# Eight-layer attention network on 8 cores: first loads and values reordered, splits read from PSUM, GpSimd held before the last normalisation

### What is the reference?

```python
# L0: three residual blocks; 16 heads of 64
x = attention(ln(x), ln(x)) + x            # phase 0, "self"
x = attention(ln(x), ctx) + x              # phase 1, "cross"
u, gate = split(ln(x) @ ff_Wp + ff_bp)
x = (u * gelu(gate)) @ ff_Wo + ff_bo + x   # phase 2, "ff", hidden 1024
# L1: 8 heads of 256, masked, normalised after the sum
out = attention(x, ctx, mask) @ Wo + x
x = (out - mean(out)) * rsqrt(var(out) + EPS) * gamma + beta   # phase 3, "l1"
# L2: x + attention(ln(x), ctx)            # phase 4, "cross"
# L3: as L0                                # phases 5 self, 6 cross, 7 ff

def attention(x, ctx, Wq, Wk, Wv, Wo, bo):
    q, k, v = x @ Wq, ctx @ Wk, ctx @ Wv
    attn = softmax(q @ k.T * scale)        # for each head
    return (attn @ v) @ Wo + bo
```

### What was edited?

- Loads: the context's two transfers are issued after the sixth unit instead of after the fourth; hidden biases, bias rows (each broadcast to 128 partitions) and mask after the eighth unit instead of the sixth.
- Start: ScalarE splits `x` before it rounds the second unit, and rounds units up to the fifth before the first step; VectorE splits `x` before its low parts and makes the whole low part of the second unit (GpSimd none of it).
- Phase 0: the first two value products go to steps 1 and 2, from the place before step 0 and step 0.
- The affine part of the split of `x` is written in place in PSUM and split from there (`hTf` is gone); the context's split writes `cS` from PSUM directly; the end of the L1 layer works in place in `psM`.
- In self and cross phases GpSimd waits at step 8 for VectorE's last normalisation of that phase before it goes on with low parts.
- Newton steps take `tensor_scalar` with two scalars from SBUF in place of `scalar_tensor_tensor`; the last one writes to PSUM, and `Z` is made by `scalar_tensor_tensor` with that PSUM column broadcast.

The core of the diff (declarations and semaphore bookkeeping left out):

```diff
-VALUE_STEPS = {0: (1, 0), 4: (0, 1), 6: (1, 1)}
+def value_steps(ph):
+    return {1: (0, 0), 2: (1, 0), 4: (0, 1), 6: (1, 1)} if ph == 0 else {0: (1, 0), 4: (0, 1), 6: (1, 1)}
...
 def pool_cols(i):
     step = SPLIT_STEP[i]
-    if i < 2:
-        return UNIT // 2
-    if i == 4:
-        return 0
-    return UNIT
+    return UNIT // 2 if i == 0 else 0 if i in (1, 4) else UNIT
...
+        rsqrt_psum = psS[1][:, 1, 0:B]
...
             def others(i):
-                if i == 3:
+                if i == RAWS - 1:
                     cs = t["ctx_768"].rearrange("b p n -> p b n")
...
-                if i == RAWS - 1:
+                if i == SLOTS - 1:
                     sp.dma_start(hid_cols[:, :, :], t["hidden_bias_columns"]).then_inc(hidden_bias_loaded, 16)
...
                         normalise(ph, s - 2)
+                    if kind in (SELF, CROSS) and s == PAIRS:
+                        pool.wait_ge(p_ready, quad(ph, PAIRS - 1) + 1)
                     low_parts(STEP_BASE[ph] + s - 1)
...
                 of = psS[1][:, 0, 0:GT]
-                if KIND[ph] == L1:
-                    ins = act.activation(hTf[:, 1, :], of, ACT.Copy)
-                else:
-                    ins = act.activation(hTf[:, 1, :], of, ACT.Identity, scale=norm_cols[:, ph, 0, 1:2],
-                                         bias=norm_cols[:, ph, 1, 1:2])
-                ins.then_inc(h_affine["act"], 1)
-                act.wait_ge(h_affine["act"], ph + 1)
-                act.activation(hTh[:, 1, :], hTf[:, 1, :], ACT.Copy).then_inc(h_hi["act"], 1)
+                if KIND[ph] != L1:
+                    act.activation(of, of, ACT.Identity, scale=norm_cols[:, ph, 0, 1:2],
+                                   bias=norm_cols[:, ph, 1, 1:2]).then_inc(h_affine["act"], 1)
+                    act.wait_ge(h_affine["act"], ph + 1 - (ph > L1PH))
+                act.activation(hTh[:, 1, :], of, ACT.Copy).then_inc(h_hi["act"], 1)
...
                 act.activation(cTh[:, :, :], psG[n % 2][:, :].rearrange("p (c n) -> p c n", c=2), ACT.Copy).then_inc(c_hi, 1)
+                act.activation(cS[0:DB, :], psG[n % 2][0:DB, GT:2 * GT], ACT.Copy).then_inc(c_hi, 1)
...
-                if KIND[ph] == SELF:
+                if KIND[ph] == SELF and ph:
                     drain_v(ph, 0, 0, USE_AT[("V", ph, 0, 0)])
-                round_units(base)
+                if ph:
+                    round_units(base)
...
             round_units(-3)
-            round_units(-2)
             act.wait_ge(ident_ready, 2)
             act.wait_ge(norms_loaded, 16)
             split_x(0)
+            round_units(-2)
             round_units(-1)
+            round_units(0)
...
-                        done[b] = link(dve.scalar_tensor_tensor(newton_u[:, k, b:b + 1], y, var_eps[:, b:b + 1], y,
-                                                                ALU.mult, ALU.mult))
+                        done[b] = link(dve.tensor_scalar(newton_u[:, k, b:b + 1], y, y, var_eps[:, b:b + 1],
+                                                         ALU.mult, ALU.mult))
                     for b in range(B):
                         dve.wait_ge(ln_step, done[b])
-                        done[b] = link(dve.scalar_tensor_tensor(newton_y[:, k + 1, b:b + 1], newton_u[:, k, b:b + 1],
-                                                                -3.0 * NEWTON_C[k] ** 2, newton_y[:, k, b:b + 1],
-                                                                ALU.add, ALU.mult))
+                        to = last[:, b:b + 1] if k == 2 else newton_y[:, k + 1, b:b + 1]
+                        done[b] = link(dve.tensor_scalar(to, newton_u[:, k, b:b + 1], -3.0 * NEWTON_C[k] ** 2,
+                                                         newton_y[:, k, b:b + 1], ALU.add, ALU.mult))
...
-                return dve.tensor_scalar(to[:, b, :], of[:, b, :], moments[:, b, 0:1], newton_y[:, 3, b:b + 1],
-                                         ALU.subtract, ALU.mult)
+                return dve.scalar_tensor_tensor(to[:, b, :], of[:, b, :], moments[:, b, 0:1],
+                                                rsqrt_psum[:, b:b + 1].to_broadcast([P, D]), ALU.subtract, ALU.mult)
...
-                dve.tensor_tensor(cTl[:, :, :], psG[n % 2][:, :].rearrange("p (c n) -> p c n", c=2),
-                                  cTh[:, :, :].bitcast(F32), ALU.subtract).then_inc(g_drained["dve"], 1)
-                dve.wait_ge(*drained(n))
-                dve.tensor_copy(cS[0:DB, :], cTh[0:DB, 1, :].bitcast(F32)).then_inc(c_ready, 1)
-                dve.tensor_copy(cS[DB:P, :], cTl[DB:P, 1, :].bitcast(F32)).then_inc(c_ready, 1)
+                dve.wait_ge(c_hi, 2)
+                dve.tensor_tensor(cTl[:, :], psG[n % 2][:, 0:GT], cTh[:, 0, :].bitcast(F32), ALU.subtract).then_inc(c_ready, 1)
+                dve.tensor_tensor(cS[DB:P, :], psG[n % 2][DB:P, GT:2 * GT], cTh[DB:P, 1, :].bitcast(F32),
+                                  ALU.subtract).then_inc(g_drained["dve"], 1)
...
             norm(0, lambda b: dve.wait_ge(x_loaded, 16))
-            low_parts(-3)
             dve.wait_ge(norms_loaded, 16)
             split_x(0)
+            low_parts(-3)
             low_parts(-2)
...
             def attention(ph):
                 for s in range(AHEAD):
                     pair(ph, s)
-                if KIND[ph] == SELF:
+                if KIND[ph] == SELF and ph:
                     values(ph, 0, 0)
```

More of the change, by code:

```diff
@@ L141, in bank_uses @@
             yield from [("QK", ph, t) for t in range(AHEAD)]
-            if kind == SELF:
+            if kind == SELF and ph:
                 yield ("V", ph, 0, 0)
@@ L150, in bank_uses @@
                     yield ("QK", ph, t + AHEAD)
-                if kind == SELF and t in VALUE_STEPS:
-                    yield ("V", ph, *VALUE_STEPS[t])
+                if kind == SELF and t in value_steps(ph):
+                    yield ("V", ph, *value_steps(ph)[t])
         elif kind == L1:
@@ L210, in span @@
     if kind in (SELF, CROSS):
-        first, last = {"Q": (3 * n, 4 * n + 2), "K": (3 * n, 4 * n + 2), "V": (5 * n, 6 * n + 1),
+        first, last = {"Q": (3 * n, 4 * n + 2), "K": (3 * n, 4 * n + 2), "V": (5 * n, 6 * n + (2 if ph == 0 else 1)),
                        "O": (4 * n + LAG + 2, 4 * n + LAG + 5)}[w]
@@ L315, in build @@
         OH, OL = sb("OH", [P, 8, GT], F32R), sb("OL", [P, 8, GT], F32R)
-        hTf = sb("hTf", [P, 2, GT])
         hTh, hTl = sb("hTh", [P, 2, GT], F32R), sb("hTl", [P, 2, GT], F32R)
         cRaw = sb("cRaw", [P, B, 2 * P])
-        cTh, cTl = sb("cTh", [P, 2, GT], F32R), sb("cTl", [P, 2, GT], F32R)
+        cTh, cTl = sb("cTh", [P, 2, GT], F32R), sb("cTl", [P, GT], F32R)
         cS = sb("cS", [P, GT], F32R)
@@ L322, in build @@
         GE = sb("GE", [P, 2, GT])
-        R1, R2 = sb("R1", [P, B, D]), sb("R2", [P, B, D])
         ident = sb("ident", [P, P])
@@ L605, in attention @@
                         load_table(ACT.Gelu)
-                    if KIND[ph] == SELF and s in VALUE_STEPS:
-                        drain_v(ph, *VALUE_STEPS[s], USE_AT[("V", ph, *VALUE_STEPS[s])])
+                    if KIND[ph] == SELF and s in value_steps(ph):
+                        drain_v(ph, *value_steps(ph)[s], USE_AT[("V", ph, *value_steps(ph)[s])])
                     if s == PAIRS + LAG:
@@ L672, in link, with token_moments @@
                 return links[0]
-            def token_moments(of, b_ready, with_means=None):
+            def token_moments(of, b_ready, with_means=None, last=rsqrt_psum):
                 done = [0] * B
@@ L722, in split_x @@
                 of = psS[0][:, 0, 0:GT]
[L723 to L730, removed]
+                if KIND[ph] != L1:
+                    dve.tensor_scalar(of, of, norm_cols[:, ph, 0, 0:1], norm_cols[:, ph, 1, 0:1],
+                                      ALU.mult, ALU.add).then_inc(h_affine["dve"], 1)
+                    dve.wait_ge(h_affine["dve"], ph + 1 - (ph > L1PH))
+                dve.tensor_copy(hTh[:, 0, :], of).then_inc(h_hi["dve"], 1)
                 for c, e in enumerate(("dve", "act")):
                     dve.wait_ge(h_hi[e], ph + 1)
-                    dve.tensor_tensor(hTl[:, c, :], hTf[:, c, :], hTh[:, c, :].bitcast(F32), ALU.subtract).then_inc(h_lo, 1)
+                    dve.tensor_tensor(hTl[:, c, :], psS[c][:, 0, 0:GT], hTh[:, c, :].bitcast(F32),
+                                      ALU.subtract).then_inc(h_lo, 1)
             def split_context():
                 n = USE_AT[("C",)]
-                dve.wait_ge(c_hi, 1)
-                dve.tensor_tensor(cTl[:, :, :], psG[n % 2][:, :].rearrange("p (c n) -> p c n", c=2),
-                                  cTh[:, :, :].bitcast(F32), ALU.subtract).then_inc(g_drained["dve"], 1)
-                dve.wait_ge(*drained(n))
-                dve.tensor_copy(cS[0:DB, :], cTh[0:DB, 1, :].bitcast(F32)).then_inc(c_ready, 1)
-                dve.tensor_copy(cS[DB:P, :], cTl[DB:P, 1, :].bitcast(F32)).then_inc(c_ready, 1)
```

(23 more changed lines are left out.)

### What does the profiler show before the change?

How to read it: one execution, slowest core, us unless ns; L and a number is a source line. 1 busy time by engine, 2 the same in 40 slices (tenths; PEclk the granted TensorE clock), 3 DMA queues, 4 the chain that set the end, 5 groups by cost and what they waited for, 6 DMA issues and landing times.

```text
span 333.6 us, 6525 instructions; the slowest of 8 cores (323.3 to 333.6 us)
## 1 busy us (share of the span) xinstructions
PE 308.2 (92%) x2464; PEld 271.5 (81%) x2464; DVE 188.0 (56%) x502; ACT 201.3 (60%) x572; POOL 207.4 (62%) x119
## 2 busy tenths in 40 slices
PE   7793989999999996999999999989999999989996
PEld 7683878987879996799999878778878777867995
DVE  4453465377684432246553976775555676675643
ACT  2364657548894864766673578835965655882232
POOL 1526868703996499469787057992599753794000
PEclk9898799999999999999999999999999999997999
DMA  6989933740256279647555111452344350000001
GB/s 171 248 196 230 253 86 116 138 114 2 65 144 176 62 120 223 165 144 208 158 184 137 56 64 37 150 172 87 127 128 126 103 152 0 3 2 0 2 0 33
DMA packets 27631, 38.21 MB, mean 115 GB/s; under 512 B 2512, under 2 KB 16720, under 8 KB 27472
## 3 DMA queue, kind: packets, MB, share of 16 engines
q1 hardware_dynamic: 27456, 37.77, 42.5%
q10 hardware_dynamic: 144, 0.02, 0.0%
HBM read 37.52 MB, written 0.26 MB: 113 GB/s over the span
## 4 chain that ended last, share of the span: by engine, by line
PE 64%; DVE 14%; DMA 9%; POOL 5%; SPq 4%; ACT 3%; issue 2%; DVEq 0%; ACTq 0%
PE psG L923 9%; PE psG L925 7%; PE psG L924 7%; PE psS L1077 6%; PE psM L923 6%; DMA raw<-in_L_xattn_a_Wv 5%; DVE PT L769 5%; PE psM L925 4%; PE psM L924 4%; POOL WL L476 4%; PE psT L1065 3%; DMA raw<-in_L_xattn_Wv 3%; DVE Pr L764 3%; PE psS L1179 2%; PE psS L1049 2%; PE psS L1065 2%
## 5 line engine op out<-in xcount | busy, mean ns | idle before, releaser
L476 POOL TENSOR_TENSOR WL<-raw,WH 128x1024 fp32r<-128x1024 f32 (+1 forms) x67 | 159.3, 2392 | 54.4 <-ACT WH L517 54.4
L517 ACT ACTIVATE WH<-raw 128x1024 fp32r<-128x1024 f32 x68 | 71.6, 1063 | 17.4 <-DMA raw<-in_L_xattn_a_Wv 6.0
L544 ACT ACTIVATE Pr<-psS,negmax 128x128 f32<-128x128 f32 x176 | 62.2, 371 | 10.9 <-DVE negmax L752 10.7
L483 POOL TENSOR_TENSOR Pr<-Pr,rsum 128x512 f32<-128x512 f32 x39 | 40.6, 1041 | 41.6 <-DVE rsum L757 41.5
L923 PE MATMUL psG<-hTh,WH 128*128 128x256 f32 x192 | 59.3, 309 | 0.3 <-DVE WL L818 0.3
L924 PE MATMUL psG<-hTl,WH 128*128 128x256 f32 x192 | 55.3, 288 | 0.0
L925 PE MATMUL psG<-hTh,WL 128*128 128x256 f32 x192 | 55.2, 288 | 0.0
L923 PE MATMUL psM<-WH,OH 128*128 128x256 f32 x144 | 44.4, 308 | 2.6 <-DVE OL L884 2.5
L773 DVE TENSOR_SCALAR QK<-psG 128x512 f32<-128x512 f32 (+1 forms) x48 | 26.8, 557 | 29.2 <-PE psG L925 27.0
L923 PEld LDWEIGHTS psG<-hTh,WH 128*128 128x128 f32 x192 | 37.4, 195 | 5.3 <-issue 3.2
L924 PE MATMUL psM<-WL,OH 128*128 128x256 f32 x144 | 40.9, 284 | 0.0
(11 more groups left out here) (105 smaller groups left out, 613.0 us busy)
## 6 DMA issues: line engine op xcount, KB each, us to landing
raw<-in_L_xattn_Wq SPq DMA_DIRECT2D x10, 512.0 KB, 4.9
raw<-in_L_xattn_Wo SPq DMA_DIRECT2D x10, 512.0 KB, 4.1
raw<-in_L_xattn_a_Wq SPq DMA_DIRECT2D x4, 512.0 KB, 6.3
raw<-in_L_xattn_a_Wo SPq DMA_DIRECT2D x4, 512.0 KB, 9.1
raw<-in_L_xattn_Wk SPq DMA_DIRECT2D x8, 256.0 KB, 3.9
raw<-in_L_xattn_Wk SPq DMA_DIRECT2D x16, 128.0 KB, 4.2
raw<-in_L_xattn_ff_Wp SPq DMA_DIRECT2D x8, 256.0 KB, 3.7
raw<-in_L_xattn_Wv SPq DMA_DIRECT2D x8, 256.0 KB, 3.7
```

Source lines behind the costliest of these rows:

```text
L476: pool.tensor_tensor(WL[:, i % SLOTS, part], raw[:, i % RAWS, part], WH[:, i % SLOTS, part].bitcast(F32), ALU.subtract).then_inc(lo_done[" ...
L483: pool.tensor_tensor(p4, p4, rsum[:, s % RING, :].unsqueeze(2).to_broadcast([P, 4, P]), ALU.mult).then_inc(p_ready, 1)
L517: act.activation(WH[:, i % SLOTS, :], raw[:, i % RAWS, :], ACT.Copy).then_inc(hi_done, 1)
L544: ins = act.activation(Pr[:, s % RING, h * P:(h + 1) * P], head_scores_of(ph, s, h), ACT.Exp, bias=negmax[:, s % RING, h:h + 1], accum_out ...
```

### How long did it take before?

| | |
|---|---|
| time, median of 3 runs | 334.25 us (333.11 to 338.07) |
| the profiled execution | 335.35 us, span of its slowest core 333.6 us |
| spans of the cores | 323.3 to 333.6 us |
| mean granted TensorE clock of the cores | 0.972 to 0.995 |
| TensorE busy (slowest core) | 308.2 us, 92% |
| VectorE, ScalarE, GpSimd busy | 188.0, 201.3, 207.4 us |
| one low part on GpSimd (L476), x67 | 2392 ns |
| context's low part, copies to `cS` (L738, L741) | 0.70 and 1.02 us of the chain |

### What did the forecast say?

The prediction took TensorE, busy for 92% of the slowest core's span, as the bound, with only its waits to win. Gains of 4 + 1.5 + 3 + 0.8 + 0.7 = 10 us took 334.25 to 324 us, range 319 to 330.

### Did it help?

New time over old: 0.9672, so faster.

The changed kernel takes 324.79 us (median of 4 runs). Against the kernel before, in the same rounds, the ratio is 0.9672 (95% interval 0.9563 to 0.978): faster by about 3.3%, some 11 us of 335. One of the four executions took 352.15 us with a granted clock of 0.83 to 0.92 on one die; ratios here leave out such executions, and any that took over 1.5% more than the fastest of the same kernel. The profiled execution took 324.75 us, the spans of its cores 317.7 to 322.9 us (before 323.3 to 333.6).

What follows compares the result with a forecast made beforehand.

Steps and rivals of the forecast that it cites:

- the loads: Phase 0: with 1.3 MB moved behind the eighth unit, the seventh lands about 5 us sooner; counted as 4 us.
- the start: Start of the kernel: TensorE's 1.60 us wait for ScalarE's half of the split of x goes; gain 1.5 us.
- the hold of GpSimd: Phase ends: with GpSimd held, every last normalisation takes 1.15 us, against 2.6 in four of five; gain 3 us.
- the context: Context's split: most of 1.02 us of VectorE copies in the chain goes; gain 0.8 us.
- the Newton steps: Layer ends: three steps of 214 ns become perhaps 150 each, the PSUM broadcast returning some; gain 0.7 us.
- The premise that only waits can be won: Whole kernel: TensorE is busy for 92% of the slowest core's span, so only its waits can be won back.
- The way to the other side: All five phase ends: held low parts come late for the products, costing 12 us, giving 336 us; no separate chance given.

### Why was the prediction right in its sum and wrong in its terms?

The prediction added five gains, 4 us for the loads, 1.5 us for the start, 3 us for the hold of GpSimd, 0.8 us for the context and 0.7 us for the Newton steps, and came to 324 us from 334.25. Measured were 324.79 us and a ratio of 0.9672. The sum was right by luck: two terms were too small, one gave nothing, and one had its mechanism wrong. Nor do the parts add: put back or taken out one at a time, they cost 8, none, 6, 1.6 and 2.9 us in that order, against some 11 won together.

**The main cause.** Phase 0 became 8.6 us shorter on the median core (its end moved from 69.2 to 60.6 us), of some 11 us in all; from the slowest core before to the slowest after it is 4.7 of 10.7 us. Its largest part is the order of the first loads, once the other parts are there. With only that order put back, the changed kernel took 332.1 and 333.8 us, about 8 us more, and phase 0 ended 5.9 us later on the median core and 7.4 us later on the latest. The path is the one that was predicted: the seventh weight unit, behind 1.3 MB of biases, bias rows and mask, lands late; ScalarE waits for it (6.4 us on one core), and TensorE behind ScalarE (6.6 us there). The other gains that runs show come from VectorE no longer standing behind GpSimd, at the last normalisation of a phase, at the context's copies and at the Newton steps.

**The premise that only waits can be won.** The prediction counted waits of TensorE alone. Of the 10.7 us by which the slowest core's span became shorter, 3.7 us is busy time for the same matmuls (308.2 to 304.5 us), while the granted clock was higher: before, it fell to 0.95 or 0.96 in one of the last two cross phases on seven of eight cores, and after on none.

**Loads: 4 us predicted, about 8 measured.** The mechanism was right and the term half its size. It was sized on the wait of one core in the kernel before. How late the unit lands differs by core (rounded at 26.4 to 33.1 us with the old order in the changed kernel), and the slowest core counts. On that core TensorE's granted clock in the stretch of 20 us with the stall was 0.80 against 1.00 without it, and 0.50 at its end; the term left this out.

**Start: 1.5 us predicted, none measured.** With the old order of the start put back the kernel took 324.2 us. The median core then ends phase 0 1.6 us later, but the latest core does not. The split of `x` through SBUF put back behaves alike: 324.8 us.

**Hold: 3 us predicted, about 6 measured, from a misread row.** The term took the last normalisation for 2.6 us in four of five phases, and for 1.15 us in the one where GpSimd stands still. In the kernel before it took 2.6 us in the three cross phases and 1.15 us in both self phases, and GpSimd did not stand still there. Slowest core, at the end of phase 0:

```profile
55.40 7.55 POOL L476 TENSOR_TENSOR WL<-raw,WH 128x1024 fp32r<-128x1024 f32 x3
...
57.18 1.16 DVE L764 TENSOR_TENSOR Pr<-Pr,rsum 128x512 f32<-128x512 f32 x1
```

So 1.15 us was itself part waiting: with GpSimd held it took 0.69 us in all five. Without the hold the changed kernel took 331.4 us, some 6 us more: in the cross phases the normalisation goes back to 2.6 us, and TensorE waits 3.7 us. On four of eight cores the clock also drops to 0.96 in one or both of the last two cross phases; such a phase then takes 38.4 to 38.7 us, where it takes 37.2 at a clock of 1.00 and 35.5 with the hold. But the hold alone, put into the kernel before, gave a ratio of 0.9994 (0.9949 to 1.0039). It only moves GpSimd's low parts onto the Newton steps that follow, where the longest one-column operation then takes 2.4 us, with a median of 0.21.

**Newton steps: 0.7 us gain predicted; the step that failed in its mechanism.** The prediction took them for shorter operations, 150 ns for 214. That is what `tensor_scalar` takes on one column with two immediates (149 ns in the kernel before, L692); with scalars from SBUF the new steps are longer, 265 and 206 ns for 214 and 157, and `Z` takes 478 ns for 409; TensorE's wait for `Z` on the slowest core rose from 1.1 to 4.4 us. Yet with the old steps put back the kernel took 327.7 us, about 2.9 us more: the phases after which an old step met a low part of GpSimd, 4 and 5, became 1.7 us longer each. The new form is worth its longer operations because it does not wait for GpSimd, a reason that the prediction did not have.

**Context: 0.8 us predicted, 1.6 measured.** The old split put back gave 326.4 us, and phase 0 ended 2.2 us later on the median core: on the slowest core one of its two copies took 2.5 us behind GpSimd, the other 0.29. The term priced the copies' own time; most of it was waiting.

**The way to the other side did not come.** The rival was that the held low parts come late for the products at the phase ends and cost 12 us. GpSimd stood up to 2.5 us in a hold, 8.1 us in all, but TensorE's only waits for a low part from GpSimd, 1.0 and 2.2 us on two cores, lie in the first 13 us.

**What the parts share.** The Trainium skill, page "SBUF — State Buffer", section "Who interferes with whom", states that a VectorE instruction with two inputs in SBUF contends with a GpSimd instruction that reads SBUF, and one with at most one such input, outside the two-port modes, does not. This case's traces agree: the normalisation, with two SBUF inputs, took 691 ns with GpSimd held and about 2600 ns in three of five phases without; the old Newton step, with two, up to 2407 ns; the new one, with a single input beside its scalars, never above 275 ns on any core. The context's copies have a single SBUF input and stood all the same, for up to 2.5 us; whether they ran in such a mode no view here shows.

**Why the loads gain so little in the kernel before.** With only the new order of the loads in the kernel before, the ratio was 0.9949 (0.9891 to 1.0008); with the hold as well, 0.9894 (0.9782 to 1.0006). In both, TensorE waits just 0.5 us for the exponentials behind the seventh unit, on every core. But now one of the context's copies stands behind GpSimd on all eight cores (2.3 us or more), where in the kernel before it did so on four, and TensorE's longest wait for what follows it is 2.7 to 3.1 us. So part of the gain goes to a wait that only the new split of the context takes away.

**What stays open.** No run has the loads and the context's split together without the rest, so how much each further part adds is not measured. With loads and hold alone phase 0 ends at 67.5 us on the median core, in the changed kernel with the old Newton steps at 61.0; that start, split and context together free these 6.5 us is a difference between two kernels, not a run of its own. In the kernel with loads and hold TensorE also waited, on one core, 2.7 us for the first split and 2.3 us for a low part.

### What carries over to other kernels?

A wait that is taken away is worth what the next wait behind it allows: price parts of a change together, on the slowest core, and with the clock that falls after a stall. Where VectorE shares its time with long GpSimd operations, look at the maximum of a short operation, not at its median; here, moving the GpSimd operation out of one VectorE chain put it into the next, and the gain came only when that next chain took a single SBUF input or read PSUM. Issue bulk loads that are needed late behind the last load that the first phase waits for, and look at what waits next: here that order alone gained nothing that could be told from none.

### What was not expected of the hardware?

- A VectorE operation that stands behind GpSimd may stand through several: the last normalisation took 7.22 us, through three low parts in a row (6.99 us), on four cores of one execution with only the loads reordered; elsewhere it took 2.6 us.
- On one column `tensor_scalar` took 265 ns with two scalars from SBUF and 206 ns with one of them an immediate; `scalar_tensor_tensor` on the same data took 214 and 157 ns.
- A 128x256 `scalar_tensor_tensor` with a broadcast PSUM column took 478 ns, the `tensor_scalar` that it replaced 409 ns.
